# Moving pair four's first norm and exponentials ahead of the routing in a fused RWKV and mixture-of-experts kernel

**Trace summary.** The page is one execution under the profiler, slowest core; times in us unless marked ns, Lnnn a source line. Parts: engine busy times, 40 slices in busy tenths (PEclk is TensorE's granted clock), DMA queues, the critical chain, the costliest instruction groups (busy, mean ns, idle before and its releaser), DMA issues.

```text
span 422.9 us, 5786 instructions
## 1 busy us (share of the span) xinstructions
PE 407.5 (96%) x2126; PEld 203.9 (48%) x2126; DVE 305.7 (72%) x544; ACT 211.8 (50%) x404; POOL 38.9 (9%) x59
## 2 busy tenths in 40 slices
PE   7799898999999999999999999999999999999996
PEld 5488643443445444444454444444444444444442
DVE  5997969999858897588556897688657554544555
ACT  5888694666577355434558345343254233233232
POOL 3352203122200000101100000100100000000000
PEclk9999999999999999999999999999999999999999
DMA  7937022236000010000000010000000010000001
GB/s 239 336 117 243 5 74 74 76 105 231 2 2 0 0 52 0 0 2 1 2 0 2 1 50 2 0 2 0 0 2 0 2 50 2 0 1 2 0 1 51
DMA packets 11453, 18.24 MB, mean 43 GB/s; under 512 B 1184, under 2 KB 7328, under 8 KB 11424
## 3 DMA queue, kind: packets, MB, share of 16 engines
q1 hardware_dynamic: 11136, 17.83, 12.6%
q10 hardware_dynamic: 288, 0.04, 0.1%
HBM read 15.77 MB, written 2.10 MB: 42 GB/s over the span
## 4 chain that ended last, share of the span: by engine, by line
PE 77%; DVE 15%; ACT 4%; issue 3%; POOL 1%; DMA 1%; DVEq 0%; ACTq 0%
PE ps_acc L961 25%; PE ps_up L884 24%; PE ps_gate L884 24%; DVE G L612 3%; DVE h_lo L519 2%; DVE G L601 2%; DVE hidden L671 2%; DVE G L606 1%; DVE w_lo L664 1%; DMA x_nat<-in_x 1%; PE ps_h L813 1%; PE ps_h L836 1%; ACT L397 1%; PE ps_h L846 1%; POOL rs L496 1%
## 5 line engine op out<-in xcount | busy, mean ns | idle before, releaser
L397 ACT ACTIVATE hidden<-ps_gate 128x512 f32<-128x512 f32 x96 | 57.3, 596 | 179.4 <-PE ps_gate L884 179.1
L671 DVE TENSOR_TENSOR hidden<-hidden,ps_up 128x512 f32<-128x512 f32 x96 | 65.7, 686 | 99.5 <-PE ps_up L884 84.7
L961 PE MATMUL ps_acc<-h_hi,w_hi 128*128 128x512 f16 x192 | 72.8, 379 | 4.3 <-DVE h_lo L519 4.1
L884 PE MATMUL ps_gate<-xn_hi,w_hi 128*128 128x512 f16 (+1 forms) x204 | 74.3, 364 | 0.9 <-POOL w_lo L514 0.9
L884 PE MATMUL ps_up<-xn_hi,w_hi 128*128 128x512 f16 (+1 forms) x204 | 74.3, 364 | 0.0
L884 PE MATMUL ps_up<-xn_lo,w_hi 128*128 128x512 f16 (+1 forms) x204 | 74.3, 364 | 0.0
L884 PE MATMUL ps_up<-xn_hi,w_lo 128*128 128x512 f16 (+1 forms) x204 | 74.3, 364 | 0.0
L884 PE MATMUL ps_gate<-xn_hi,w_lo 128*128 128x512 f16 (+1 forms) x204 | 74.3, 364 | 0.0
L884 PE MATMUL ps_gate<-xn_lo,w_hi 128*128 128x512 f16 (+1 forms) x204 | 74.3, 364 | 0.0
L961 PE MATMUL ps_acc<-h_lo,w_hi 128*128 128x512 f16 x192 | 72.8, 379 | 0.0
L961 PE MATMUL ps_acc<-h_hi,w_lo 128*128 128x512 f16 x192 | 72.8, 379 | 0.0
(11 more groups left out here) (151 smaller groups left out, 391.6 us busy)
## 6 DMA issues: line engine op xcount, KB each, us to landing
w_stage<-in_weights SPq DMA_DIRECT2D x24, 384.0 KB, 3.1
x_nat<-in_x SPq DMA_DIRECT2D x8, 256.0 KB, 3.9
ctxT<-in_ctx SPq DMA_DIRECT2D x8, 256.0 KB, 4.9
xT<-in_xt SPq DMA_DIRECT2D x8, 256.0 KB, 5.5
out_y<-xT SPq DMA_DIRECT2D x8, 256.0 KB, 2.0
gate_w<-in_gate ACTq DMA_DIRECT2D x1, 32.0 KB, 2.8
par<-in_params ACTq DMA_DIRECT2D x1, 4.0 KB, 2.4
```

Of the source, the lines that this page charges most:

```text
L397: nc.scalar.activation(hidden_of(d), bank_of(ps_gate[:, d % 2, :], d), ACT.Silu, scale=GU_UNSCALE).then_inc(silu_ready, 1)
L671: nc.vector.tensor_tensor(h, h, bank_of(ps_up[:, d % 3, :], d), ALU.mult).then_inc(prod_ready, 1)
L884: last = nc.tensor.matmul(acc, w[:, n % NJ, col], xx[:, kh, tok], start=(kh == 0 and i == 0), stop=(kh == KH - 1 and i == 2))
L961: last = nc.tensor.matmul(ps_acc[:, m, :], w[:, j, col], h[:, n % SRING, :], start=(j == 0 and i == 0), stop=(j == NJ - 1 and i == 2), ski ...
```

**Timings so far.**

| | before |
|---|---|
| median of 3 runs | 424.73 us (424.48 to 424.78) |
| the profiled execution | 424.68 us |
| its span in the profile | 422.9 us |
| TensorE busy (PE) | 407.5 us, 96% |
| VectorE busy (DVE) | 305.7 us, 72% |
| ScalarE busy (ACT) | 211.8 us, 50% |
| GpSimd busy (POOL) | 38.9 us, 9% |
| TensorE idle until low parts of hidden (line 519) are written | 4.1 us |

**Reference program.**

```python
# x, ctx: 16 batches x 128 tokens x 256 channels
x = x + tanh(g_xattn) * wkv(time_decay, time_first, k=layernorm(x), v=ctx)
n = layernorm(x)
c = top-8 of softmax(n @ gate_w.T) over 32 experts, those under 0.05 dropped, the rest normalised
for each expert e:                       # 32 experts, 96 hidden units
    g, u = split(n @ w_gate_up[e].T)
    acc += (silu(g) * u) @ w_down[e].T * c[:, e]
out = x + tanh(g_ffn) * acc

def wkv(...):                            # a recurrence over the tokens, per channel
    y_t = (A + exp(u + k_t) * v_t) / (B + exp(u + k_t))
    A, B = exp(w) * A + exp(k_t) * v_t, exp(w) * B + exp(k_t)
```

**Patch.** Numbers are those of the code: "pair four" is `p = 3`.

- Pair 3's statistics for the first norm go from ScalarE (sums and squares) to VectorE, before the routing; its GpSimd step, norm, key transposes (into a bank of `ps_acc`) and exponentials go before the unit loop, beside the first routing's and pair 2's exponentials. The exponential's table is asked for by a small activation first.
- Norms are signalled by batch, and pair 0's second norm is transposed batch by batch, with the matmuls of its low part between; ScalarE does it before the low part of slice 4.
- VectorE makes the low parts of weight slices 8 to 10 sooner, and ScalarE the high parts of 9 and 10; pair 2's first scan goes from m = -6 to m = 0, and its second from m = 2 to m = 1.
- `dve_inverse` in the loop waits for the last low part of hidden before it lets GpSimd go.

```diff
...
         def keys_at(p):
-            return {0: ps_up[:, 0, :], 1: ps_acc[:, 0, :], 2: ps_acc[:, 1, :]}.get(p, ps_h[:])
+            return {0: ps_up[:, 0, :], 1: ps_acc[:, 0, :], 2: ps_acc[:, 1, :], 3: ps_acc[:, 0, :]}.get(p, ps_h[:])
...
+        def normed_at(p):
+            return ps_up[:, 0, :] if p == 0 else tail_at(p)
         def tokens(p):
...
             for j in range(OPEN, NJ):
-                if j not in POOL_LOWS and j > OPEN and m == (j - 9 if j < 11 else j - 8):
+                if j not in POOL_LOWS and j > OPEN + 2 and m == (j - 9 if j < 11 else j - 8):
                     return j
...
             if p >= XRING:
-                sp.wait_ge(xn1_ready, p - XRING + 1)
+                sp.wait_ge(xn1_ready, PAIR * (p - XRING + 1))
             sp.dma_start(x_nat[:, p % XRING, :, :],
...
             for i in range(PAIR):
-                last = nc.scalar.activation(xn1[:, p % 2, i, :], x_nat[:, p % XRING, i, :], ACT.Identity,
-                                            bias=nm1[:, p, i, :], scale=rs1[:, p, i, :])
-            last.then_inc(xn1_ready, 1)
+                nc.scalar.activation(xn1[:, p % 2, i, :], x_nat[:, p % XRING, i, :], ACT.Identity,
+                                     bias=nm1[:, p, i, :], scale=rs1[:, p, i, :]).then_inc(xn1_ready, 1)
...
             for i in range(PAIR):
-                last = nc.scalar.activation(xn2[:, p % 2, i, :], nat[:, i, :], ACT.Identity,
-                                            bias=nm2[:, p, i, :], scale=rs2[:, p, i, :])
-            last.then_inc(xn2_ready, 1)
+                nc.scalar.activation(xn2[:, p % 2, i, :], nat[:, i, :], ACT.Identity,
+                                     bias=nm2[:, p, i, :], scale=rs2[:, p, i, :]).then_inc(xn2_ready, 1)
...
             act.wait_ge(xnT_ready, p + 1)
-            nc.scalar.copy(xn_hi[:, :, tokens(p)], tail_at(p).rearrange("p (k t) -> p k t", k=KH)).then_inc(xh_ready, 1)
+            nc.scalar.copy(xn_hi[:, :, tokens(p)],
+                           normed_at(p).rearrange("p (k t) -> p k t", k=KH)).then_inc(xh_ready, 1)
...
             weight_high(act, 5)
-            act_weight_low(act, 4)
             act_norm2(act, 0)
+            act_weight_low(act, 4)
             act_x_high(act, 0)
...
             act_norm1(act, 2)
-            act_sums1(act, ch, 3)
             act_silu(act, 2)
             weight_high(act, 8)
+            weight_high(act, 9)
             act_norm2(act, 1)
...
             act_x_high(act, 1)
+            nc.scalar.activation(table_warm[:], halfpow[:, 0:1], ACT.Exp)
+            act_norm1(act, 3)
             act_route_exp(act, 0)
             act_exp(act, 2)
+            act_exp(act, 3)
             for m in range(-OPEN, NU):
...
                     act_route_exp(act, g)
-                if (p := pair_at(m, None, 1, 8)) is not None:
+                if (p := pair_at(m, None, 1, 8)) is not None and p > 3:
                     act_exp(act, p)
                 if m == -6:
-                    weight_high(act, 9)
+                    weight_high(act, 10)
                 if (g := routed_at(m, 3)) is not None:
...
                     act_ctx(act, 2)
-                    act_squares1(ch, 3)
                 if m == -4:
                     act_comb(act, 0)
-                    act_norm1(act, 3)
                 if (n := cast_at(m)) is not None:
...
                     act_norm1(act, p)
-                if OPEN + 2 <= m + 10 < NJ:
+                if OPEN + 3 <= m + 10 < NJ:
                     weight_high(act, m + 10)
...
         def pool_scale1(pool, ch, p):
-            pool_rsqrt(pool, ch, p, ve1, rs1, less1, nm1, var1_ready, nm1_ready, dev1 if p > 2 else None)
+            pool_rsqrt(pool, ch, p, ve1, rs1, less1, nm1, var1_ready, nm1_ready, dev1 if p > 3 else None)
...
             pool_scale2(pool, ch, 1)
+            pool_scale1(pool, ch, 3)
             for m in range(-OPEN, NU):
-                if m == -6:
-                    pool_scale1(pool, ch, 3)
                 if (p := pair_at(m, None, -7, -5)) is not None and p > 3:
...
             stats(ch, x_nat[:, p % XRING], st1, mv1, p)
+            if p == 2:
+                dve_first_shift2(dve)
             nc.vector.tensor_scalar(less1[:, p], mv1[:, p, :, 0:1], -1.0, None, ALU.mult)
...
-        def dve_inverse(dve, ch, kh):
+        def dve_inverse(dve, ch, kh, behind=None):
             den = G[:, kh, 0:PAIR, 0:T]
+            if behind is not None:
+                dve.wait_ge(hl_ready, behind + 1)
             nc.vector.sem_inc(sums_ready, 1)
...
             dve_stats1(dve, ch, 2)
-            dve_first_shift2(dve)
             dve_scan(dve, ch, 1, 0)
...
             dve_prod(dve, 2)
-            dve_x_low(dve, 1)
+            dve_stats1(dve, ch, 3)
             dve_weight_low(dve, 8)
+            dve_x_low(dve, 1)
+            dve_weight_low(dve, 9)
             dve_route_logits(dve, ch, 0)
...
                     dve_h(dve, 1)
-                if (d := projected_at(m)) is not None:
-                    dve_prod(dve, d)
                 if m in (-3, -2):
                     dve_low(dve, m + 3)
+                if (d := projected_at(m)) is not None:
+                    dve_prod(dve, d)
+                if m == -6:
+                    dve_weight_low(dve, 10)
                 if 3 <= m + 1 < NU:
...
                     dve_values(dve, ch, p)
-                if (p := pair_at(m, 0, 3, 12)) is not None:
+                if (p := pair_at(m, 6, 3, 12)) is not None:
                     dve_scan(dve, ch, p, 0)
-                if (p := pair_at(m, 8, 4, 13)) is not None:
+                if (p := pair_at(m, 7, 4, 13)) is not None:
                     dve_scan(dve, ch, p, 1)
...
                 if (p := pair_at(m, 9, 6, 15)) is not None:
-                    dve_inverse(dve, ch, 0)
+                    dve_inverse(dve, ch, 0, m + 1)
                 if (p := pair_at(m, 10, 7, 16)) is not None:
-                    dve_inverse(dve, ch, 1)
+                    dve_inverse(dve, ch, 1, m + 1)
                 if (p := pair_at(m, 11, 8, 17)) is not None:
...
         def pe_keys(pe, p):
-            pe.wait_ge(xn1_ready, p + 1)
-            if p >= 3:
+            if p > 3:
                 pe.wait_ge(below_ready, p // 2)
...
             for i in range(PAIR):
+                pe.wait_ge(xn1_ready, PAIR * p + i + 1)
                 for kh in range(KH):
...
-        def pe_first_x_diff(pe):
+        def pe_first_normalised(pe):
-            pe.wait_ge(xn2_ready, 1)
-            diff = ps_up[:, 2, :]
+            xnT, diff = by_half(normed_at(0)), by_half(ps_up[:, 2, :])
             for i in range(PAIR):
+                pe.wait_ge(xn2_ready, i + 1)
                 for kh in range(KH):
-                    nc.tensor.matmul(diff[:, kh * PTOK + i * T:kh * PTOK + (i + 1) * T],
-                                     xn2[:, 0, i, kh * P:(kh + 1) * P], ident[:], start=(i == 0 and kh == 0), stop=False,
-                                     skip_group_check=True)
+                    last = nc.tensor.transpose(xnT[:, kh, i, :], xn2[:, 0, i, kh * P:(kh + 1) * P], ident[:])
+                if i == PAIR - 1:
+                    last.then_inc(xnT_ready, 1)
+                for kh in range(KH):
+                    nc.tensor.matmul(diff[:, kh, i, :], xn2[:, 0, i, kh * P:(kh + 1) * P], ident[:],
+                                     start=(i == 0 and kh == 0), stop=False, skip_group_check=True)
             pe.wait_ge(xh_ready, 1)
             for kh in range(KH):
-                last = nc.tensor.matmul(diff[:, kh * PTOK:(kh + 1) * PTOK], minus[:], xn_hi[:, kh, tokens(0)],
+                last = nc.tensor.matmul(ps_up[:, 2, kh * PTOK:(kh + 1) * PTOK], minus[:], xn_hi[:, kh, tokens(0)],
                                         start=False, stop=(kh == KH - 1), skip_group_check=True)
...
+        def by_half(bank):
+            return bank.rearrange("p (k s t) -> p k s t", k=KH, t=T)
         def pe_normalised(pe, p):
-            pe.wait_ge(xn2_ready, p + 1)
-            xnT = tail_at(p).rearrange("p (k s t) -> p k s t", k=KH, t=T)
+            pe.wait_ge(xn2_ready, PAIR * (p + 1))
+            xnT = by_half(tail_at(p))
             for i in range(PAIR):
...
             for m in range(KH):
-                if n == 0 and m == 1:
-                    pe.wait_ge(F_ready, KH * 3)
+                if n == 0 and m == 0:
+                    pe.wait_ge(F_ready, KH * 4)
                 if j == 0 and g:
...
             pe_warm(pe, 12)
-            pe_normalised(pe, 0)
+            pe_first_normalised(pe)
             pe.wait_ge(wl_act, len(PE_LOWS))
-            pe_first_x_diff(pe)
             first_high(pe, 0)
...
             first_low(pe, 4)
+            pe_keys(pe, 3)
             for m in range(-OPEN, NU):
...
                     pe_logits(pe, PAIR * g + 1)
-                if (p := pair_at(m, None, 1, 8)) is not None:
+                if (p := pair_at(m, None, 1, 8)) is not None and p > 3:
                     pe_keys(pe, p)
```

(12 more changed lines are left out.)

**Outcome.** Change in run time: -1.7%.

The changed kernel takes 417.79 us (median of 4, 417.48 to 417.81) against 424.75 us for the kernel before on the same chip (424.48 to 425.21). The ratio is 0.9833 with a 95% interval of 0.9816 to 0.9850: it is faster by 1.7%, or 7.0 us. The forecast was 420.1 us, 4.6 us of gain, with a range down to 418.8.

A forecast was written before the change was run, and what follows sets the result against it. TensorE bounds the kernel, busy 407.5 of 422.9 us, so gains come only from its idle time before about 101 us. Terms: 3.9 + 1.2 - 0.3 = 4.8 us, less 0.2, giving 420.1 us, range 418.8 to 422.2.

The forecast's parts named there:

- the head start of pair 3: Before the unit loop: pair 3's early norm and exponentials and a filled 36 us gap bring VectorE to 60 us nearly 4 us ahead.
- waits of 60 to 100 us: TensorE's waits in the unit loop, where VectorE had no slack, should go, for a gain of 3.9 us.
- The deduction of 0.2 us: Taken off the 4.8 us sum for what VectorE would still owe between 90 and 100 us.
- the opening: At the start of the kernel: gains of 0.3 us end in the wait for a residual, so nothing is credited.
- The wait near 50 us: TensorE's wait of 1.47 us there falls to about 0.3 us, credited as 1.2 us of gain.
- the charge for the later silu: The fifth silu comes 0.8 us later, charged as a loss of 0.3 us.
- a chain through the two table loads: Pair 3's exponentials between silus cost two table loads of 1.28 us each; VectorE idles 3.97 us for the silu behind them.
- The slow low parts: A low part on VectorE takes 1.53 us instead of 0.69 where GpSimd works beside it; no separate gain was credited.

**Why the forecast had the direction right and the size wrong.**

**The main cause.** Before, TensorE waited again and again, from 50 to 102 us, most often for VectorE's low parts of hidden (once for a weight low part of GpSimd and once for a residual of VectorE), and by 106 us it was 6.9 us later than after the change; behind that both kernels run alike. Two causes put VectorE behind, and they add up, because they make different waits. Pair 3's statistics, norm and exponentials in the unit loop: moved ahead of it alone, they took the kernel from 424.96 to 421.37 us, 3.6 us, all of it won before 72 us. The moment at which GpSimd is let go, since its weight low parts hold up VectorE's low parts of hidden (1.54 us instead of 0.69, three times): with the later release alone the kernel went from 425.12 to 422.89 us, 2.2 us; taken out of the changed kernel it cost 2.0 us. Putting the weight parts and scans back in their old order cost 0.7 us, and putting the old opening back about 0.4 us (its median said 0.9 us, with a spread of 2.9 us). 3.6 + 2.1 + 0.7 + 0.4 = 6.8 of the 7.0 us measured.

**What bounds the kernel** was read rightly: TensorE, whose waits, the tail aside, all lie before 102 us. The gain came from there and nowhere else.

**The step that failed first: that the head start of pair 3 makes all waits of 60 to 100 us go, and that they are worth their idle time.** The forecast had VectorE reach 60 us nearly 4 us ahead, took the waits behind that as gone, and priced them at their idle time, 3.9 us. The head start came as forecast: with pair 3 early alone, the low part of unit 3 started 3.65 us sooner. But it removed only the waits before 72 us, 3.1 us of the 5.4 us by which TensorE's pieces moved from 57 to 106 us in the full change. The waits at 77.33 and 97.43 us stayed, behind low parts that GpSimd held up, and went with the later release of GpSimd, which the forecast gave no price: 2.0 us in the traces both ways. The sooner weight parts and scans gave the last 0.2 us. The size was low as well: the idle time between 60 and 104 us is 4.06 us, not 5.4, since a matmul is shown busy for 0.38 us where the next could have started after 0.22 us, and each of the seven waits hides 0.16 us. The term was short by 1.5 us. That the forecast came as near as it did is partly luck, because it credited the head start with waits that another part of the change removed. The deduction of 0.2 us for what VectorE would still owe from 90 to 100 us was wrong too: nothing was owed, and with pair 3 early alone it would have been 0.9 us.

**The second step that failed: the opening.** The forecast let its gain end in the wait for pair 1's residual (the forecast counted it as pair two's). That wait is there, but it is only 0.2 us longer than the stream, before and after. And the residual itself came 0.53 us sooner after the change, 0.4 us of it because VectorE's gap between the two reciprocals before it was 0.15 instead of 0.56 us, for a reason that stays open. With the old opening put back, TensorE was 0.69 us late at 26 us, the wait swallowed 0.3 us of that, and all that follows came 0.40 us later. Of the 2.3 us between 420.1 and 417.8 us, the waits of 60 to 104 us are 1.5, the deduction 0.2 and the opening 0.5.

**The wait near 50 us** and the charge for the later silu, 1.2 - 0.3 = 0.9 us together, came out as 1.0 us (from 0.53 us sooner at 26 us to 1.52 us sooner at 57 us). The sum of the two was right.

**The account of the cause** was half right. The forecast told a chain through the two table loads: silu late, VectorE idle 3.97 us, no slack afterwards. With the exponentials alone put back into the loop of the changed kernel, VectorE idled 1.73 us and the kernel took 419.02 us, 1.2 us more; that is a third of the 3.6 us that pair 3 is worth. The norm and the statistics are the likely home of the rest, but no run took them apart, so that is not shown. The slow low parts were named (1.53 us for 0.69), but given no price of their own, and they were worth 2.0 to 2.2 us. Because VectorE is busy 19.4 to 19.8 of 20 us from 60 to 100 us, most of each 0.85 us lost on it comes through to TensorE (three make 2.55 us).

**The range** was too narrow on the side of more gain. Its lower end, 418.8 us, left 1.3 us for all terms together to be larger, and the waits of 60 to 100 us alone took 1.5 us more.

**What to carry to other kernels.**

To price a wait of TensorE, take the distance between the starts of the two matmuls around it less the distance in a stream, not the idle time that the profile shows: short waits of a busy TensorE, between matmuls of 512 columns, cost about 0.16 us each beyond it here. A lead of a full engine doesn't remove the waits that a collision further on makes: price each wait by what ends it. When an in-order engine is full, look among its instructions for those that take longer than their kind, and at what GpSimd does beside them; letting GpSimd go one instruction later was worth 2 us here. One profile a kernel leaves a few tenths of a microsecond open: the opening alone varied by 0.9 us between kernels that share it. Lay the same instruction of both traces side by side, piece by piece: the growth of the difference says where each part of a gain was made, and that it was kept.

**What the runs showed of the hardware.**

- **GpSimd and VectorE hold each other up in some pairs of instructions, and not in others.** A low part of hidden (VectorE, two inputs in SBUF) that meets GpSimd's weight low part ends 0.55 us after GpSimd does, so 1.54 us instead of 0.69. In the other order GpSimd takes 2.23 us instead of 1.64. A product with one input in PSUM (0.68 us) and a reciprocal (1.75 us) run beside it at their usual length. The Trainium skill, SBUF — State Buffer, Who interferes with whom, says that a VectorE instruction with two SBUF inputs contends with a GpSimd instruction that reads SBUF, and that the later one fully blocks; these traces agree on all four counts.
- **A switch of ScalarE's tables cost 1.28 us and at most 0.12 us beside it.** In the run with the exponentials back, the load stands at 53.69 us, and the exponential starts at 54.98 us; the instruction before the load began at 52.84 us and took 0.83 us. It started 0.85 us before the load, where the same kind of instruction starts 0.73 us before its successor without a load (52.11 to 52.84 us); that is the 0.12 us. The Trainium skill, ScalarE: Activation LUTs, What ACT_TABLE_LOAD costs, adds about 1.38 us of drain to its 1.283 us for each switch; no such time as 1.38 us stands on either side of the load here, and the measurement decides.
- **A matmul of 512 columns in f16 takes 0.22 us in a stream and holds the engine busy in the profile for 0.38 us.** So with the same 2126 matmuls fewer waits show fewer of these tails, and that accounts for the 0.9 us by which busy TensorE fell. The ends are modelled; the 0.22 us are read from starts.
